# Choosing a tile's experts one step sooner in a fused graph attention and mixture-of-experts kernel

### What does this kernel compute?

```python
def _L0_gnn_ref(h, adj, a):
    wh1 = h @ a[:D, :]
    wh2 = h @ a[D:, :]
    e = jax.nn.leaky_relu(wh1 + wh2.T, negative_slope=0.2)
    att = jax.nn.softmax(jnp.where(adj > 0, e, NEG_INF), axis=1)
    return att @ h

def _L0_ffn_ref(x, Wr, br, W1, b1, W2, b2):
    logits = xf @ Wr + br
    topk_logits, topk_idx = jax.lax.top_k(logits, 2)
    gates = jax.nn.softmax(topk_logits, axis=1)
    combine = jnp.zeros((T, E)).at[jnp.arange(T)[:, None], topk_idx].add(gates)
    for e in range(64):
        h = jax.nn.relu(xf @ W1[e] + b1[e])      # 128 -> 256
        y = h @ W2[e] + b2[e]                    # 256 -> 128
        out = out + combine[:, e:e + 1] * y

x = x + _L0_gnn_ref(_layernorm(x), adj, a)
x = x + _L0_ffn_ref(_layernorm(x)[None], Wr, br, W1, b1, W2, b2)[0]
```

### What was edited?

The logits of tile t-2 go on TensorE behind `weigh(0)` instead of behind `weigh(1)`. VectorE chooses the experts of tile t-2, not of t-3, in step t, and does it behind `softmax_pass` instead of ahead of it. Ranks and slots of the tile follow in the same step, where they followed one step later, and the scatters are spread over steps 4 to 12 instead of 5 to 13. In the steps past the last attention tile TensorE's order becomes transpose, logits, ranks. No operation is added, removed or resized, and no buffer is added.

```diff
-        PLACE_AT = {v1 + 2: b for b, (v0, v1) in enumerate(BATCHES)}
-
-        SCATTER_AT = {5: ((0, 0), (0, 1), (1, 0)), 6: ((1, 1),), 7: ((2, 0), (2, 1), (3, 0)), 8: ((3, 1), (4, 0), (4, 1)),
-                      9: ((5, 0), (5, 1)), 10: ((6, 0), (6, 1), (7, 0), (7, 1)), 11: ((8, 0), (8, 1)), 12: ((9, 0), (9, 1)),
-                      13: ((10, 0), (10, 1))}
+        PLACE_AT = {v1 + 1: b for b, (v0, v1) in enumerate(BATCHES)}
+
+        SCATTER_AT = {4: ((0, 0), (0, 1), (1, 0)), 5: ((1, 1),), 6: ((2, 0), (2, 1), (3, 0)), 7: ((3, 1), (4, 0), (4, 1)),
+                      8: ((5, 0), (5, 1)), 9: ((6, 0), (6, 1)), 10: ((7, 0), (7, 1), (8, 0)), 11: ((8, 1), (9, 0), (9, 1)),
+                      12: ((10, 0), (10, 1))}
@@ TensorE, step
                     transpose_p(2)
+                    if has(t - 2):
+                        logits_ahead()
                     weigh(0)
+                    if has(t - 2):
+                        logits_of_tile()
                     if t in PLACE_AT:
                         ranks_ahead(PLACE_AT[t])
                     weigh(1)
                     if t in PLACE_AT:
                         ranks(PLACE_AT[t])
-                    if has(t - 2):
-                        logits_ahead()
-                        logits_of_tile()
                     weigh(2)
-                elif t >= NT:
+                elif has(t - 2):
+                    row_transposed()
+                    logits_ahead()
+                    logits_of_tile()
                     ranks_ahead(PLACE_AT[t])
-                    if has(t - 2):
-                        row_transposed()
                     ranks(PLACE_AT[t])
-                    if has(t - 2):
-                        logits_ahead()
-                        logits_of_tile()
@@ VectorE, step
                 if has(t - 1) and t > 1:
                     attended(t - 1, q)
-                if has(t - 3) and t <= NT - 1:
-                    choose(t - 3)
                 if has(t + 1):
                     softmax_pass(t + 1, q)
                 if t == 1:
                     attended(0, q)
+                if has(t - 2):
+                    choose(t - 2)
                 if has(t + 2):
                     masked(t + 2, par)
...
                 if t in PLACE_AT:
                     place(PLACE_AT[t])
-                if has(t - 2) and t >= NT - 1:
-                    choose(t - 2)
```

### Where does the old version spend its time?

How to read it: one execution, slowest core, us unless ns; L and a number is a source line. 1 busy time by engine, 2 the same in 40 slices (tenths; PEclk the granted TensorE clock), 3 DMA queues, 4 the chain that set the end, 5 groups by cost and what they waited for, 6 DMA issues and landing times.

```text
span 179.7 us, 3861 instructions
## 1 busy us (share of the span) xinstructions
PE 146.2 (81%) x1254; PEld 128.0 (71%) x1255; DVE 131.2 (73%) x465; ACT 81.4 (45%) x174; POOL 80.8 (45%) x102
## 2 busy tenths in 40 slices
PE   6399599899989999997518999999989999996000
PEld 2164399788979888885404998989989999995000
DVE  4684998889999999856400998798768888885053
ACT  0226898999987887612001223333323333332000
POOL 2482004411188688768720046464535546456200
PEclk9958969999999999997556999999999999999755
DMA  4999998785545899401118999999998110101375
GB/s 110 281 386 413 334 289 258 263 271 199 170 145 160 230 339 339 145 30 49 46 28 219 305 309 302 288 276 279 287 298 264 33 44 29 48 30 44 57 286 149
DMA packets 38612, 36.08 MB, mean 201 GB/s; under 512 B 2872, under 2 KB 35424, under 8 KB 38590
## 3 DMA queue, kind: packets, MB, share of 16 engines
q1 hardware_dynamic: 32272, 29.40, 52.9%
q0 software_dynamic: 1984, 3.81, 6.2%
q10 hardware_dynamic: 4334, 2.59, 5.2%
HBM read 28.84 MB, written 6.94 MB: 199 GB/s over the span
## 4 chain that ended last, share of the span: by engine, by line
PE 47%; DVE 21%; DMA 12%; issue 9%; POOL 5%; ACT 3%; ACTq 1%; DVEq 1%; POOLq 0%; SPq 0%
PE bank L788 15%; PE bank L798 15%; PE bank L718 6%; DVE low L967 5%; DVE soft L943 5%; DMA pT<-expert_rows 4%; DMA x_sb<-in_x_dram 3%; POOL padded_rows L470 3%; PE bank L806 2%; DMA padded_rows<-rows 2%; PE bank L777 2%; DMA adj_sb<-padded_rows 2%; PE bank L710 2%; ACT soft L565 2%; PE bank L641 2%
## 5 line engine op out<-in xcount | busy, mean ns | idle before, releaser
L495 POOL DMA_INDIRECT expert_rows<-relu_s,dst_i x36 | 34.5, 958 | 41.5 <-ACT relu_s L595 40.0
L1030 DVE TENSOR_SCALAR hidden<-bank,b1T 128x96 f32<-128x96 f32 x128 | 34.6, 312 | 17.4 <-PE bank L788 15.3
L798 PE MATMUL bank<-hidden,w_ring 128*128 128x96 f32 x256 | 39.0, 275 | 0.2 <-DVE soft L1045 0.2
L788 PE MATMUL bank<-pT,w_ring 128*128 128x96 f32 x256 | 37.8, 271 | 0.6 <-ACT pT L587 0.3
L718 PE MATMUL bank<-hx,pT 128*128 128x129 f32 (+1 forms) x242 | 34.1, 287 | 1.8 <-ACT pT L555 1.5
L788 PEld LDWEIGHTS bank<-pT,w_ring 128*128 128x128 f32 x256 | 33.5, 191 | 1.2 <-issue 1.2
L798 PEld LDWEIGHTS bank<-hidden,w_ring 128*128 128x128 f32 x256 | 33.7, 192 | 0.4 <-issue 0.4
L718 PEld LDWEIGHTS bank<-hx,pT 128*128 128x128 f32 (+1 forms) x242 | 29.8, 192 | 3.7 <-ACT pT L555 3.2
L470 POOL DMA_INDIRECT padded_rows<-rows x22 | 28.2, 1280 | 6.9 <-issue 5.8
L595 ACT ACTIVATE relu_s<-bank,gate 128x128 f32<-128x128 f32 x36 | 13.2, 367 | 32.0 <-PE bank L806 30.7
L478 POOL TENSOR_TENSOR rstd<-ve,neg_half 128x1 f32<-128x1 f32 (+1 forms) x11 | 10.0, 913 | 31.6 <-DVE ve L957 31.5
(11 more groups left out here) (110 smaller groups left out, 175.2 us busy)
## 6 DMA issues: line engine op xcount, KB each, us to landing
w_ring<-in_L_ffn_W_dram SPq DMA_DIRECT2D x64, 256.0 KB, 4.6
adj_sb<-in_adj_dram SPq DMA_DIRECT2D x10, 677.0 KB, 4.4
padded_rows<-w_ring SPq DMA_DIRECT2D x1, 2394.0 KB, 16.2
adj_sb<-padded_rows ACTq DMA_DIRECT2D x1, 1396.5 KB, 10.8
adj_sb<-padded_rows SPq DMA_DIRECT2D x1, 598.5 KB, 7.3
expert_rows<-relu_s,dst_i POOLq DMA_INDIRECT x36, 2.9
x_sb<-in_x_dram SPq DMA_DIRECT2D x2, 256.0 KB, 4.4
pT<-expert_rows SPq DMA_DIRECT2D x2, 256.0 KB, 3.9
```

What stands on the lines that cost most here:

```text
L495: pool.indirect_dma_start(y_dram, bass.IndirectOffsetOnAxis(ap=dst_i[:, m:m + 1], axis=0), y_rows[:, m % OUTS, :], None).then_inc(y_out[m ...
L788: last = pe.matmul(h_bank[k][:, c * CAP:(c + 1) * CAP], w1_ring[:, s, c * P:(c + 1) * P], xT[:, at:at + CAP], start=True, stop=True)
L798: last = pe.matmul(y_bank[k][:, 0:CAP], w2_ring[:, s, c, :], hidden[:, e % 4, c, 0:CAP], start=(c == 0), stop=(c == HC - 1))
L1030: dve.tensor_scalar(hidden[:, e % 4, c, 0:CAP], h_bank[e % 2][:, c * CAP:(c + 1) * CAP], b1T[:, c, e:e + 1], 0.0, ALU.add, ALU.max).then_i ...
```

### What were the times without the change?

| | |
|---|---|
| median of 3 runs | 180.96 us |
| lowest and highest run | 180.42, 183.73 us |
| profiled execution, its own time | 181.42 us |
| its span in the trace | 179.7 us |
| its mean granted TensorE clock, share of full | 0.903 |
| TensorE matmul busy | 146.2 us (81%) |
| VectorE busy | 131.2 us (73%) |
| ScalarE busy | 81.4 us (45%) |
| GpSimd busy | 80.8 us (45%) |

### What was expected?

VectorE was taken to bound the attention's steps, GpSimd's scatter queue the end behind them. The last scatter ending at 90.3 instead of 91.36 us gains 1.1 us, less 0.3 for small waits: 180.2 us, range 178.0 to 182.4.

### What happened to the run time?

Change in run time: +2.0%.

| | before | after |
|---|---|---|
| median | 180.69 us | 184.16 us |
| lowest and highest run | 180.35, 183.73 | 183.72, 184.80 |
| profiled execution, its own time | 181.42 | 183.72 |
| its span | 179.7 | 182.0 |

The medians are of four runs each. The ratio is 1.0201, with an interval of 1.0156 to 1.0246: the change makes the kernel slower by about 3.5 us, clear of the noise; whether by more than 2% is not settled.

The account below looks back on a forecast made before the run.

Parts of the forecast that it names:

- The idea behind the forecast: Tail: the new table leaves 8 scatters instead of 10 behind the power of tile 9, 2.5 us less.
- GpSimd's queue of scatters sets the end, and two of them go from behind the power of tile 9: Behind the last step: the queue is the path, about 1.26 us a scatter; two scatters fewer, 2.5 us less.
- the sum: Tail: attention ends 1.5 us later, last slots at about 87.7 us, two scatters take 2.6, ending at 90.3, not 91.36.
- The last power no longer waits 1.0 us behind scatters: Last tile's chain: its power is no longer held 1.0 us by scatters queued ahead of it.
- One more placing stands ahead of the last pass, 0.7 us: Ahead of the last tile's softmax pass: one more placing, three operations, 0.7 us in all, delays that pass.
- The power meets the pass in each step, 1.9 us, exponent 0.85 us late: Each step: GpSimd's power meets the softmax pass, taking 1.87 us instead of 0.57; the exponent comes about 0.85 us later.
- VectorE has room for the late exponent, so the step should keep its length of about 5.7 us: Attention steps: choose, mask and placing cover the late exponent; step length stays about 5.7 us, give or take 0.1.
- The rival: Eight full steps: VectorE waits for logits, 0.3 us each, 2.4 us, about 182.3 us; slower by over 2%: 0.06.
- The experts' part is untouched: Experts, behind the scatters: the change was claimed to leave this part as it was.

### Why was the prediction wrong?

The forecast was 180.2 us, within 178.0 to 182.4: a gain of about 0.8 us. Measured were 184.16 us against 180.69: 3.5 us slower, outside the range.

The main cause: the choice used to stand, 0.5 to 0.8 us long, between the statistics of a tile and the softmax pass of the next. Moved behind the pass, it no longer shields GpSimd's power, which every exponent waits for in ScalarE's order. The power now meets VectorE's pass or mask in every full step (1.9 us instead of 0.57), and where three scatters stand ahead of it in GpSimd's queue, two of them meet a mask and a pass (2.47 and 2.18 us instead of 0.96). In that step the scatters and the power together held the exponent back by 4.3 us. From the first softmax pass to the last the kernel takes 56.86 us instead of 53.32. Moving the choice behind the pass and nothing else, with logits, ranks and scatters in their old steps, made it 56.58 us, and the kernel 1.7% slower (0.7 to 2.75%); the whole of that loss lay in the one step behind three scatters, 9.05 us instead of 5.68. With the choice made sooner, but a straight line on VectorE in place of the power, it was 53.92 us.

The parts of the 3.54 us, by differences of such stretches: with one scatter instead of three between the power of step 4 and that of step 5 the stretch was 54.83 us, so the queue is 2.03; the line takes off 0.91 more, put down to the meetings of the other steps; 0.60 is left for the placing that now stands ahead of the last pass, net of waits that went.

The idea behind the forecast was sound where the power did not stand in its way. With the line in place of the power, the changed order ended its last scatter 71.54 us behind the first pass and the old order 72.95, a gain of 1.4 us; the kernel before took 73.01 us, the kernel after 75.82.

Point by point:

- *GpSimd's queue of scatters sets the end, and two of them go from behind the power of tile 9.* Right in direction, small in size. From the last pass to the last scatter's end 18.96 us against 19.69: a gain of 0.73 us, where the sum had 1.76 (its end at 90.3 us less its last pass at 72.37, against 91.36 less 71.67 before). The last slots came 15.04 us behind the last pass, better than the 15.3 of the sum. But the two scatters behind them took 3.92 us, not 2.6: they started late and ran 1.35 and 1.34 us, as the row of the last scatter before (1.34 us) already said.
- *The last power no longer waits 1.0 us behind scatters.* Missed in part: it stood behind the last of the three that the new table puts into step 10, and came 0.57 us behind its variance (84.21 us). GpSimd after:

```profile
83.79 0.96 POOL L470 DMA_INDIRECT padded_rows<-rows  x1 [1.58 <-DVE rows L934]
84.78 0.66 POOL L478 TENSOR_TENSOR rstd<-ve,neg_half 74x1 f32<-74x1 f32 x1
...
90.04 1.35 POOL L470 DMA_INDIRECT padded_rows<-rows  x1 [0.84 <-issue]
91.70 1.34 POOL L470 DMA_INDIRECT padded_rows<-rows  x1 [0.30 <-issue]
```

- *One more placing stands ahead of the last pass, 0.7 us.* Right; VectorE's busy time in the stretch grew from 49.30 to 50.70 us, of which the placing is 0.7; the other 0.7 us were not traced.
- *The power meets the pass in each step, 1.9 us, exponent 0.85 us late.* Right for the meeting, and short for the exponent in the step where scatters queue (4.3 us). It was read from a single meeting of the trace before, where there were three of eleven, and the one that was read had come about by a scatter ahead of the power and not by a missing choice: the row held the warning of the queue. The Trainium skill, SBUF — State Buffer, "Who interferes with whom", has the rule for the meeting itself; the trace after agrees, with nine powers of 1.74 to 1.91 us beside a pass or a mask and two of 0.57 and 0.66 us in the tail.
- *VectorE has room for the late exponent, so the step should keep its length of about 5.7 us.* This is the step that failed. It holds where choice, mask and placing all stand in the step: the passes at 62.55, 68.32 and 74.08 us are 5.8 us apart. It fails around the step without a placing: that one is short (47.66 less 42.94, or 4.7 us), and the next took 7.19 us, with a wait of 0.83 us for logits; with one scatter instead of three it still took 7.10. And it fails behind the three scatters: 7.70 us, with a wait of 1.84 us, where with one scatter the step took 5.77. I had costed the power as one operation that meets one pass, and had put the scatters ahead of it at nothing in the full steps. It is the end of an in-order queue, and I had not laid the new table of scatters over the short steps.
- *The rival: VectorE waits for logits, 0.3 us in each of eight steps, 182.3 us.* The right wait at the wrong size. It came three times (1.48, 0.83, 1.84 us; 4.2 us in all, where VectorE before waited 1.9 us for TensorE), and I gave being slower by over 2% a chance of 0.06.
- *The experts' part is untouched.* It took 0.62 us longer. In the window of ten microseconds from 6 us behind the last scatter the granted clock was 0.91 of full speed, where it was 1.00 before: the level of 1.2 GHz, to which it fell in the tail, lasted further into the experts. How much of this is due to the change was not settled by these runs.

What stays open: no run with the exact power taken off GpSimd has a time, only those with the line, and the total time of these was blurred by the clock. All shares of the 3.54 us come from differences of single profiles, and no run has the meeting with the pass alone, without scatters ahead of the power. That the power is what costs the time when the choice alone is moved is read from the trace; that move was not run together with the line.

### What carries over to other kernels?

An operation between two others may be doing work by standing there: before moving it, list what other engines start at its beginning and what they would start against in its place. Small operations on GpSimd that another engine's order hangs on must be costed together with everything ahead of them in GpSimd's queue, and in the shortest step, not in the mean one. Rebalancing a table of background work (scatters) by one step is a change to every foreground operation that shares its queue.

### What did the runs show of the hardware?

- Scatters, not only the power, are stretched by VectorE's passes and masks, which have two SBUF inputs. Issued 0.2 to 0.3 us into one, they took 2.12 to 2.48 us where a scatter without a meeting took 0.96 us, and ended 0.8 to 1.1 us behind its end. Issued 0.1 us ahead of a mask (64.74 us in the kernel after, the mask at 64.85), a scatter took 1.10 us.
- The time of the whole kernel also hangs on when TensorE's clock comes back behind the idle tail. It fell to 0.50 (1.2 GHz) in the tail of every profiled execution. In the kernel before it was 1.00 from 97.36 us on, 6 us behind the last scatter. In the kernel with the line on VectorE it stayed at 0.50 until 14 us behind it, and of the 4.3 us gained ahead of it on the kernel after 3.1 were lost again, most of it in this way: the rest behind the last scatter took 92.05 us instead of 88.96.
